# Second attention: the four copies of maxima into Q's rows, shared between ACT and DVE

## The diff under test

Two of the four copies of maxima into Q's rows stay with ACT, at steps 3 and 5 (they were at steps 3, 4, 5 and 6). The other two go to DVE, after its maximum at step 4. They signal a semaphore of their own, and the users of bank 7 wait for both.

```diff
+                s_md = sem("max_rows_dve")
...
-                    held = [None]
-
-                    def claim(sem_, count):
-
-                        if held[0]:
-                            pe.wait_ge(*held[0])
-                        held[0] = (sem_, count)
+                    held = []
+
+                    def claim(*readers):
+
+                        for sem_, count in held:
+                            pe.wait_ge(sem_, count)
+                        held[:] = readers
...
                                 if kt == 0:
-                                    pe.wait_ge(s_me, GH * s + g + 1)
+                                    pe.wait_ge((s_me, s_md)[g // 2], GH // 2 * s + g % 2 + 1)
...
-                                claim(s_me, GH * t)
+                                claim((s_me, t * GH // 2), (s_md, t * GH // 2))
...
-                            if 3 <= k < 3 + GH and 0 <= t - 1 < GROUPS:
-                                h = k - 3
+                            if k in (3, 5) and 0 <= t - 1 < GROUPS:
+                                h = (k - 3) // 2
                                 act.wait_ge(s_mt, t)
                                 act.activation(QT[MROW:MROW + 3, (t - 1) % RING, h, :], PS[PAD * h:PAD * h + 3, 7, :], ACT.Copy).then_inc(s_me, 1)
...
+                            if k == 4 and 0 <= t - 1 < GROUPS:
+                                dve.wait_ge(s_mt, t)
+                                for h in range(GH // 2, GH):
+                                    dve.tensor_copy(QT[MROW:MROW + 3, (t - 1) % RING, h, :], PS[PAD * h:PAD * h + 3, 7, :]).then_inc(s_md, 1)
```

More of the change, by code:

```diff
@@ L747, in _ @@
                 def _(pe):
-                    held = [None]
-                    def claim(sem_, count):
-                        if held[0]:
-                            pe.wait_ge(*held[0])
-                        held[0] = (sem_, count)
+                    held = []
[3 more added lines that the diff above has]
+                        held[:] = readers
                     def prep(b, item):
                         n = NG * b + item + 1
-                        claim(s_pe, n)
+                        claim((s_pe, n))
                         if item == XT_:
@@ L817, in _ @@
                                 pe.wait_ge(s_oe, t - 2)
-                                claim(s_yn, t - 2)
+                                claim((s_yn, t - 2))
                                 for i in range(NT):
@@ L825, in _ @@
                                 pe.wait_ge(s_yn, NG * b)
-                                claim(s_ye, b)
+                                claim((s_ye, b))
                                 for i in range(NT):
@@ L831, in _ @@
                                 pe.wait_ge(s_ye, b)
-                                claim(s_wb, b)
+                                claim((s_wb, b))
                                 for i in range(NT):
```

## The computation

```python
x = x + _L1_attn_ref(xn, L1_attn_Wq, L1_attn_Wk, L1_attn_Wv, L1_attn_Wo, L1_attn_bo) + _L1_ffn_ref(xn, ...)

def _L1_attn_ref(x, Wq, Wk, Wv, Wo, bo):          # x: 8 x 512 x 128, H = 16 heads of D = 8
    q = (x @ Wq.T).reshape(B, T, H, D).transpose(0, 2, 1, 3)
...
    s = jnp.einsum('bhtd,bhsd->bhts', q, k) / scale
    m = jnp.max(s, axis=-1, keepdims=True)
    e = jnp.exp(s - m)
    num = jnp.einsum('bhts,bhsd->bhtd', e, v)
    den = jnp.sum(e, axis=-1, keepdims=True) + EPS
    out = (num / den).transpose(0, 2, 1, 3).reshape(B, T, H * D)
    return out @ Wo.T + bo
```

## The kernel as it stood

| | |
|---|---|
| median of 3 runs | 4680.35 us (4678.05 to 4685.9) |
| profiled execution, its own time | 4689.24 us |
| its span | 4687.0 us |
| PE busy | 4181.1 us (89%) |
| DVE busy | 3296.9 us (70%) |
| ACT busy | 2394.6 us (51%) |
| POOL busy | 2580.7 us (55%) |
| exponentials of the second attention | from 490.8 to 1032.6 us of the span |

### One profiled run, no edit

One profiled execution on the slowest core, in us unless ns is written; L12 is line 12 of the kernel. 1 busy time (PEld: TensorE's weight loads), 2 busy tenths in 40 slices (PEclk: granted clock), 3 DMA queues, 4 the chain that ended last, 5 costly groups with the idle time before them and its releaser, 6 DMA issues. The chain is left out here.

```text
span 4687.0 us, 164257 instructions
## 1 busy us (share of the span) xinstructions
PE 4181.1 (89%) x68421; PEld 2669.6 (57%) x68421; DVE 3296.9 (70%) x5443; ACT 2394.6 (51%) x3268; POOL 2580.7 (55%) x3623
## 2 busy tenths in 40 slices
PE   3984888879999889998899988999889998899997
PEld 1552222225666656666566665666656666566665
DVE  4765666647777667776677766777667776677775
ACT  1653577764555445554455544555435554455543
POOL 2442111107777267773577744777547775277770
PEclk9997899989999999999999999999999999999999
DMA  2220111112232123221232221322213222132320
GB/s 63 86 78 30 60 46 46 47 36 77 75 79 70 38 64 80 75 76 47 55 80 77 75 57 45 80 76 75 66 37 79 75 74 59 43 79 73 78 69 19
DMA packets 216769, 298.38 MB, mean 64 GB/s; under 512 B 44240, under 2 KB 110800, under 8 KB 215376
## 3 DMA queue, kind: packets, MB, share of 16 engines
q1 hardware_dynamic: 216144, 288.46, 22.9%
HBM read 58.13 MB, written 14.68 MB: 16 GB/s over the span
## 5 line engine op out<-in xcount | busy, mean ns | idle before, releaser
L1412 ACT ACTIVATE ls_r<-PS 128x1024 f32<-128x1024 f32 x192 | 196.7, 1024 | 867.3 <-PE PS L1268 867.3
L1533 DVE TENSOR_TENSOR ls_a<-PS,TC 128x1024 f32<-128x1024 f32 x384 | 467.8, 1220 | 102.7 <-ACT ls_r L1412 100.4
L1543 DVE TENSOR_REDUCE ls_ss<-ls_r 128x16 f32<-128x1024 f32 x384 | 466.5, 1215 | 88.8 <-ACT ls_r L1446 88.8
L1171 POOL TENSOR_TENSOR ls_a<-ls_a,ls_q 128x1024 f32<-128x1024 f32 x192 | 452.7, 2358 | 101.8 <-DVE ls_q L1538 101.8
L1538 DVE TENSOR_TENSOR ls_q<-PS,TS 128x512 f32<-128x512 f32 x768 | 491.5, 681 | 0.0
L1191 POOL TENSOR_TENSOR ls_a<-ls_a,ls_q 128x1024 f32<-128x1024 f32 x192 | 456.5, 2377 | 0.0
L1344 PE MATMUL PS<-WO,ls_r 128*128 128x128 f32 x3072 | 403.9, 286 | 58.1 <-ACT ls_r L1449 58.1
L910 DVE TENSOR_REDUCE mxs<-PS 128x2 f32<-128x1024 f32 x256 | 310.0, 1223 | 176.9 <-PE PS L785 175.6
L1344 PEld LDWEIGHTS PS<-WO,ls_r 128*128 128x128 f32 x3072 | 367.0, 196 | 103.9 <-ACT ls_r L1449 103.9
L1268 PE MATMUL PS<-WQ,ls_xsT 128*128 128x512 f32 x768 | 385.2, 624 | 16.9 <-issue 12.6
L1446 ACT ACTIVATE ls_r<-PS 128x1024 f32<-128x1024 f32 x192 | 196.9, 1025 | 389.8 <-PE PS L1327 389.8
(11 more groups left out here) (238 smaller groups left out, 8680.5 us busy)
## 6 DMA issues: line engine op xcount, KB each, us to landing
ls_vb<-ls_vt SPq DMA_DIRECT2D x1152, 130.0 KB
ls_vb<-ls_vt SPq DMA_DIRECT2D x672, 65.0 KB
QT<-scratch SPq DMA_DIRECT2D x576, 32.0 KB
KT<-scratch SPq DMA_DIRECT2D x576, 32.0 KB
ls_xs<-XL SPq DMA_DIRECT2D x42, 256.0 KB, 3.6
WQ<-wqkv SPq DMA_DIRECT2D x6, 1536.0 KB, 6.6
ls_vb<-ls_vz SPq DMA_DIRECT2D x96, 65.0 KB
scratch<-QP SPq DMA_DIRECT2D x48, 128.0 KB, 1.8
```

The source lines that it names most:

```text
L1171: pool.tensor_tensor(a4[:, 1], a4[:, 1], b4[:, 1], ALU.add).then_inc(s_ck, 1)
L1533: nc.vector.tensor_tensor(v4(A[fq])[:, a], src, tab, ALU.mult).then_inc(done, 1)
L1543: nc.vector.tensor_reduce(ss[:, fq, a * H:a * H + H], v4(SQ)[:, a], AX.X, ALU.add).then_inc(done, 1)
```

## On the chip

Run time went down by 1.4%.

The kernel after takes 4616.2 us (median of 5 runs, 4605.1 to 4620.65), the kernel before beside it 4683.41 us: 67.2 us less, a ratio of 0.9859 with a 95% interval of 0.9844 to 0.9875. The profiled execution of after has a span of 4618.4 us, against 4687.0.

What follows compares the result with a forecast made beforehand. PE was taken to set the pace except where it waits for ACT; 25.0 plus 6.7 us of waits, scaled to 34 us over 32 slots, 85% recovered, gave about 28 us off: 4652 us, range 4640 to 4669.

Steps and rivals of the forecast that it cites:

- PE sets the pace except where it waits for ACT: Second attention, slot shown: PE busy 14.75 of 16.70 us; it waits for ACT in the stretch of the four copies.
- DVE's two copies stay off the path: DVE before step 6's maximum: 0.96 us idle absorbs copies; slip reaching PE would give about 4693 us; slower: chance 0.04.
- 0.4 was forecast: DVE's maximum of step 6 moves back about 0.4 us; PE needs its bank again only at step 10.
- the 1.36 forecast: DVE's two added copies cost at most 1.36 us a slot, from a similar PSUM-reading row of 681 ns.
- the stalls were worth 31.7 us in 500: PE's waits for exponentials (25.0 us) plus step 8 transposes (6.7), over about 30 slots: 1.06 a slot, 34 over 32.
- 85% could be had: Share of the 34 us of PE stalls recovered, as one copy each stays between exponentials: about 28 us.
- the 28 forecast: Total gain expected over 32 slots of the second attention: 85% of 34 us, about 28 us.
- the column of idle time: Profile's recorded PE idle: 25.0 and 6.7 us over 500 us; 0.42 and 0.24 us in the slot shown.
- The transposes' wait for bank 7: Step 8 transposes, needing the bank the copies read: 6.7 us over 500 us, 0.24 us in the slot shown.
- two copies are 1.18 us of ACT: Stretch of the four copies: a copy takes 588 ns, so moving two takes 1.18 us off ACT.
- the slot shown: One 16.70 us slot of the second attention: PE busy 14.75 us, ACT 13.04, DVE 11.88.
- PE's wait for the copy of the sums: Step 0 of a slot: the other large wait, forecast to remain after the change; no size given.

Runs made afterwards that it cites:

- the one with a stretch of 4.51 us: Kernel after, plus two idle ACT copies from SBUF to SBUF at steps 4 and 6, read by nobody: 4647.18 us, ratio 0.9935.
- the one with 4.65 us: Kernel after, plus two idle ACT copies reading PSUM bank 7 at steps 4 and 5, PE's next bank user waiting: 4647.26 us, ratio 0.9934.

## Looking back

### Why the direction was right and the size wrong

The main cause: two copies fewer on ACT, in the stretch of each slot in which PE waits for ACT's exponentials. The kernel went from 4683.41 to 4616.2 us. When two idle copies, which nothing reads, alike in size, source memory and rows written, were put back on ACT in that stretch, with DVE still making its two rows, it took 4686.92 us against 4680.33 for the kernel before: all of the gain was gone. With idle copies of ACT a few steps later, where it has slack, it took 4622.06 us. It is ACT's time in those steps, not its total, nor the earlier rows.

Point by point:

- That PE sets the pace except where it waits for ACT, and that relief there shortens the slot: right. From one values product of PE (exponentials times values) to the next, the stretch fell from 5.01 to 3.69 us with the same matmuls in it.
- That DVE's two copies stay off the path although they push its next maximum back: right. That maximum started 0.52 us later after the values product than before, where 0.4 was forecast. The copies take 1.42 us together, a little over the 1.36 forecast; without them (the result then lacks the maxima of two heads) the kernel took 4624.04 us and its slots were the same to 0.02 us.
- That the stalls were worth 31.7 us in 500, or 1.06 us a slot, of which 85% could be had: this term of the sum was too small. A slot that ran at full clock in both kernels lost 1.33 us where 0.90 was forecast. At full clock a batch of four slots took 65.13 us with ACT's copies as before (PE's waits filled with extra matmuls) and 60.01 us after: 5.12 us, 41 us over eight batches against the 28 forecast. The step that failed was to add up the column of idle time. It counts from a matmul's recorded end, and a lone matmul is recorded as 0.38 us long although the next could start after 0.22 us: a gap shown as 0.41 us was 0.57 us of lost time. From start to start a slot lost 1.72 us in this stretch and not the 1.07 of the column; 0.40 of it stayed, so 77% was had where 85% was forecast, but of a much larger sum. The transposes' wait for bank 7, which the forecast added as a term of its own, was worth nothing: the next matmul had to wait longer than that, for an exponential. The Trainium skill says in "Perfetto Trace Analysis", section "Tensor Engine Instruction", that TensorE's end times are estimated from the size of the instruction and not observed; the starts in this trace agree.
- That two copies are 1.18 us of ACT: too small as well. A copy is recorded as 588 ns long, but with it between them two exponentials started 1.23 us apart, and without it 0.49. A copy cost ACT 0.74 us, two of them 1.48.
- That the slot shown, at a granted clock of 1.00, stood for the stage: wrong, and it hid a whole term. From 520 to 940 us the mean clock was 0.94. In two of the four slots of a batch the clock fell from 2.4 to 1.2 GHz, once at the end of this stretch and once behind PE's wait for the copy of the sums, and a values product then took 1.94 us instead of 1.07. When the kernel before was given extra matmuls in PE's waits, with ACT's copies left alone, the stretch still took 5.01 us, the clock stayed at 1.00 and the time fell from 4680.14 to 4661.02 us; in the slots it is 3.14 us a batch, 25 us in all. The forecast had nothing for it. The page "TensorE: Matmul & The Clock Gate" of the Trainium skill, section "A second HAM failure mode: psum-queue depth-cycling", describes a clock that goes to and fro because PE pauses briefly between groups of matmuls; this trace agrees: the fall at the end of this stretch came behind gaps of 0.4 to 0.6 us.

The two terms, 41 us of stalls and 25 us of clock, make 66 us; the stage lost 65.7 us in the traces. The forecast of 28 us had the first, at two thirds of its size, and none of the second.

That the clock fell only with the longer stalls in this stretch is what three runs show: filling PE's waits kept it up with ACT as before; taking the two copies off ACT kept it up, behind the wait for the sums' copy too, although that wait stayed; and putting the load back brought it down again (0.96). Two things stay open. The same stalls stood in the two slots of a batch that ran at full clock, so they do not bring it down every time, and no run shows what decides. And of the two runs whose idle copies wrote rows 0 to 2, the one with a stretch of 4.51 us had a few falls of the clock, and the one with 4.65 us had none from 520 to 940 us.

### What to carry to other kernels

Read a stall of PE from start to start, against a place where the same matmuls run back to back, and not from the idle column; and read what an instruction costs its own engine from how far apart its neighbours start. Before one slot is taken as the pattern of a stage, look at the stage's granted clock: a small stall that recurs can cost again in a slower clock behind it, and removing the stall then saves both. An engine with slack over the whole slot can still set the pace in five steps of it, and there it can pay to hand even small work to an engine that is free just then.

### What the runs showed of the hardware

Which rows a small copy of ACT writes changed its cost. Two kernels that differ only in this, rows 0 to 2 or rows 96 to 98 of the same tile, took 4647.26 and 4686.92 us. With rows 0 to 2 the copy starts 0.49 us after the exponential before it, and the next exponential 0.48 us after the copy, each before its forerunner's record ends; with rows 96 to 98 both steps are 0.61 to 0.62 us and nothing overlaps. "ScalarE: Activation LUTs" of the Trainium skill says in the section "What ACT_TABLE_LOAD costs" that activations back to back overlap by some 93 ns; here two exponentials overlap by 0.11 us (0.60 us long, 0.49 apart), and the copies into rows 96 to 98 by nothing. That the rows read and the rows written lie apart is not needed for it: a copy of head 3 in the kernel before, from rows 96 to 98 into rows 96 to 98, also showed 0.63 and 0.61 us. What it is about the rows written was not separated further.
